# A second copy of the V projection's input, and gate-weight transposes placed earlier, in a fused transformer block

### Which function is being tuned?

```python
h = layernorm(x) * (1 + ca) + sa
q, k, v = split(rmsnorm(h) * norm_w @ [Wq, Wkv])          # 16 heads of 64
sim = tanh(headnorm(q) @ headnorm(k).T / 50) * 50 / 8
x = x + ga * (softmax(sim) @ v) @ Wo
h = layernorm(x) * (1 + cb) + sb
s = sigmoid(h @ router.T)                                  # top 2 of 4 groups, top 4 of 16 experts
combine = top4(s + bias) weights of s, normalised, * 2.5
x = x + gb * (sum_e combine[e] * down_e(silu(gate_e(h)) * up_e(h)) + shared(h))
```

### What does the change do?

The input of the projections is kept once (hQ) instead of for two batches in turn; ScalarE copies both its parts to a second pair of tiles (hV) at the end of slot 7, and the V projection reads hV. GpSimd now waits for the last QK projection of the batch before it overwrites hQ. In slot 8 the four transposes of the routing weights, and the wait for them, move from behind the scores to before the QK projection, and VectorE's copy of their result moves from step 4 to step 3 of its slot, ahead of the V eviction.

```diff
-        hX = [[sb(f"hX{a}{i}", [P, SEQ], F32R) for i in range(2)] for a in range(2)]
+        hQ = [sb(f"hQ{i}", [P, SEQ], F32R) for i in range(2)]
+        hV = [sb(f"hV{i}", [P, SEQ], F32R) for i in range(2)]
...
                     if h == 3 and batch(b + 1):
 
-                        if b >= 1:
-                            hold(pool, v_ps, HEADS * b)
+                        if live(b, h, 12):
+                            hold(pool, qk_ps, HEADS * b + h + 13)
                         pool.wait_ge(hQ_up, b + 2)
-                        nc.gpsimd.tensor_tensor(hX[(b + 1) % 2][1][:], aux[:], upQ, ALU.subtract).then_inc(hQ_rdy, 1)
+                        nc.gpsimd.tensor_tensor(hQ[1][:], aux[:], upQ, ALU.subtract).then_inc(hQ_rdy, 1)
...
-                        nc.scalar.activation(hX[(b + 1) % 2][0][:], upQ, ACT.Copy).then_inc(hQ_hi, 1)
+                        nc.scalar.activation(hQ[0][:], upQ, ACT.Copy).then_inc(hQ_hi, 1)
...
                     tanh(b, h, 1)
+                    if h == 7 and batch(b + 1):
+
+                        if live(b, h, 8):
+                            act.wait_ge(v_ps, HEADS * b + h + 9)
+                        act.wait_ge(hQ_rdy, b + 2)
+                        for part in range(2):
+                            nc.scalar.activation(hV[part][:], hQ[part][:], ACT.Copy).then_inc(hV_rdy, 1)
...
+                    if h == FFN0 + 1 and batch(c):
+
+                        pe.wait_ge(cs_rdy, b)
+                        for t in range(NT):
+                            last = nc.tensor.transpose(C16[0:2 * E, t * P:(t + 1) * P],
+                                                       cs[:, t].rearrange("p a e -> p (a e)"), ident16[:])
+                        last.then_inc(ct_ps, 1)
                     if h == 2 and batch(c):
                         output_projection(b, 6, PAIRS)
...
-                        mm3(proj_banks(b)[0][:], part(hX[(s + 12) // HEADS % 2], slice(i * P, (i + 1) * P)),
+                        mm3(proj_banks(b)[0][:], part(hQ, slice(i * P, (i + 1) * P)),
...
+                        if h == 8:
+                            pe.wait_ge(hV_rdy, 2 * (b + 2))
...
-                        mm3(proj_banks(b)[1][:, 0:GW], part(hX[(s + 8) // HEADS % 2], slice(i * P, (i + 1) * P)),
+                        mm3(proj_banks(b)[1][:, 0:GW], part(hV, slice(i * P, (i + 1) * P)),
...
-                    if h == FFN0 + 1 and batch(c):
-
-                        pe.wait_ge(cs_rdy, b)
-                        for t in range(NT):
-                            last = nc.tensor.transpose(C16[0:2 * E, t * P:(t + 1) * P],
-                                                       cs[:, t].rearrange("p a e -> p (a e)"), ident16[:])
-                        last.then_inc(ct_ps, 1)
                     if ffn and tile:
                         spread(b, tile)
...
-                    if h == FFN0 + 1 and p == 4:
+                    if h == FFN0 + 1 and p == 3:
                         dve.wait_ge(ct_ps, b)
                         V.tensor_copy(cT_sb[0:2 * E, :], C16[0:2 * E, 0:SEQ]).then_inc(cT_rdy, 1)
```

More of the change, by code:

```diff
@@ L326, in block_kernel @@
         qk_ev = sem("qk_ev")
+        hV_rdy = sem("hV_rdy")
         v_ev = sem("v_ev")
```

### What does the profiler show before the change?

The page is one execution under the profiler, slowest core; times in us unless marked ns, Lnnn a source line. Parts: engine busy times, 40 slices in busy tenths (PEclk is TensorE's granted clock), DMA queues, the critical chain, the costliest instruction groups (busy, mean ns, idle before and its releaser), DMA issues. The chain is left out here.

```text
span 1199.5 us, 26406 instructions
## 1 busy us (share of the span) xinstructions
PE 1008.8 (84%) x10284; PEld 678.6 (57%) x10284; DVE 891.2 (74%) x1903; ACT 923.3 (77%) x1290; POOL 925.3 (77%) x673
## 2 busy tenths in 40 slices
PE   2568878889998899989998899989998899968867
PEld 1335545556665666556665666556665666555544
DVE  4865677678777888778777888778777888776746
ACT  1479888788888898788888898788888898776611
POOL 2688999699878997799878997799878998875200
PEclk9778998989999999999999999999999999989979
DMA  5001000100000000100000000100000000100000
GB/s 196 0 19 28 19 19 19 37 19 20 19 28 19 20 19 20 45 19 19 19 27 19 19 20 19 45 19 19 19 19 19 19 19 19 37 19 19 1 18 10
DMA packets 19644, 30.09 MB, mean 25 GB/s; under 512 B 2112, under 2 KB 14400, under 8 KB 19392
## 3 DMA queue, kind: packets, MB, share of 16 engines
q1 hardware_dynamic: 19520, 28.40, 8.7%
HBM read 9.52 MB, written 2.10 MB: 10 GB/s over the span
## 5 line engine op out<-in xcount | busy, mean ns | idle before, releaser
L427 POOL TENSOR_SCALAR ph<-pr 128x2048 f16<-128x2048 f32 x128 | 243.4, 1901 | 150.6 <-ACT pr L478 150.5
L1046 DVE TENSOR_TENSOR pl<-pr,ph 128x2048 f16<-128x2048 f32 x128 | 335.5, 2621 | 10.8 <-POOL ph L427 10.8
L478 ACT ACTIVATE pr<-pr 128x1024 f32<-128x1024 f32 x256 | 271.3, 1061 | 0.0
L469 ACT ACTIVATE pr<-S 128x1024 f32<-128x1024 f32 x256 | 261.3, 1021 | 8.9 <-PE S L619 6.9
L618 PE MATMUL S<-QK 128*128 128x512 f16 x512 | 199.6, 390 | 47.1 <-ACT pr L469 39.2
L649 PE MATMUL O<-Vh,ph 128*128 128x65 f16 x2048 | 209.6, 198 | 5.6 <-DVE O_sb L1059 5.6
L651 PE MATMUL O<-Vh,pl 128*128 128x65 f16 x2048 | 209.8, 197 | 0.0
L650 PE MATMUL O<-Vl,ph 128*128 128x64 f16 x2048 | 209.8, 196 | 0.0
L649 PEld LDWEIGHTS O<-Vh,ph 128*128 128x128 f16 x2048 | 194.0, 100 | 15.6 <-issue 9.8
L650 PEld LDWEIGHTS O<-Vl,ph 128*128 128x128 f16 x2048 | 193.0, 101 | 12.2 <-issue 3.7
L619 PE MATMUL S<-QK,KS 128*128 128x512 f16 x512 | 196.9, 385 | 0.0
(11 more groups left out here) (205 smaller groups left out, 1995.5 us busy)
## 6 DMA issues: line engine op xcount, KB each, us to landing
KS<-QK SPq DMA_DIRECT2D x64, 256.0 KB, 3.3
x_in<-in_x SPq DMA_DIRECT2D x8, 256.0 KB, 2.9
x<-in_x SPq DMA_DIRECT2D x8, 256.0 KB, 3.5
out<-hb SPq DMA_DIRECT2D x8, 256.0 KB, 2.8
pr<-in_wqkv SPq DMA_DIRECT2D x1, 1536.0 KB, 8.9
OT<-in_wg SPq DMA_DIRECT2D x1, 576.0 KB, 11.1
OT<-in_wu SPq DMA_DIRECT2D x1, 576.0 KB, 12.0
wd_sb<-in_wd SPq DMA_DIRECT2D x1, 576.0 KB, 12.9
```

The lines of the kernel that those rows point to most:

```text
L427: nc.gpsimd.tensor_scalar(ph[:, h % 2].rearrange("p a q -> p (a q)"), pr[:, h % 2].rearrange("p a q -> p (a q)"), 1.0, 0.0, ALU.mult, ALU. ...
L469: nc.scalar.activation(pr[:, k, 2 * u:2 * u + 2, :], (S[:, 0:2, :], S[:, 0:3:2, :])[u], ACT.Tanh, scale=QSCALE * QSCALE / SOFTCLAMP).then_ ...
L478: nc.scalar.activation(half, half, ACT.Exp, scale=SOFTCLAMP * DH ** -0.5).then_inc(exp_d, 1)
L1046: V.tensor_tensor(pl[:, h % 2], pr[:, h % 2], ph[:, h % 2], ALU.subtract).then_inc(plo_rdy, 1)
```

### How long did it take before?

| | before |
|---|---|
| median of 3 runs (lowest, highest) | 1201.22 us (1197.34, 1206.37) |
| the profiled execution, its time | 1201.22 us |
| its span | 1199.5 us |
| granted TensorE clock, mean | 0.958 |
| PE busy | 1008.8 us (84%) |
| DVE busy | 891.2 us (74%) |
| ACT busy | 923.3 us (77%) |
| POOL busy | 925.3 us (77%) |

### Did it help?

Run time went up by 1.1%.

| | before | after |
|---|---|---|
| median, us (lowest, highest) | 1201.34 (1197.34, 1206.37), 4 runs | 1214.85 (1212.73, 1215.84), 4 runs |
| span of the profiled execution, us | 1199.5 | 1207.8 |
| mean granted TensorE clock in it | 0.958 | 0.966 |

The change makes the kernel slower: ratio 1.0108, 95% interval 1.0088 to 1.0128, or 13.5 us of median. The profiled execution after (1209.52 us) is the fastest of the 14 executions of its kernel.

The account below looks back on a forecast made before the run. The prediction took TensorE to set the pace over most of a batch, about 8.4 us a head. It summed 1201 + 5.6 (seven batches) + 2 (copies in the first batches) = 1209 us, 8 times in 10 between 1202 and 1216.

Parts of the forecast that it names:

- TensorE would stand until the weights are written and start the projection 2.4 us late: Slot 8, before the QK projection: TensorE waits for the gate weights until 410.1 and starts the projection at 410.45, 2.4 us late.
- Of that, 0.8 us a batch would stay: Slot 8: spread matmul starts at 414.3 instead of 413.51; its 1.27 us stand goes, 2.4 us came in ahead, 0.8 us stays.
- The ScalarE copies end inside the stand and add nothing: End of head 7: two ScalarE copies, about 1.2 us a batch, end while TensorE stands for the gate weights, adding nothing.
- The 2 us given to them in the first batches: First batches, where no transposes hide the ScalarE copies: the copies add about 2 us to the total.
- Seven batches: The 0.8 us left per batch is paid in seven batches, 5.6 us in all, with a range of 3 to 11.
- GpSimd's new wait costs nothing: GpSimd's wait for the last QK projection costs nothing: its split follows its 1.9 us cast, when that projection is over.
- The way to the other side: VectorE writes the weights before the projection is due; seven 1.27 us waits go and, with copies hidden, the time is 1193 us.

### Why the kernel became slower, and how far the prediction was right

The main cause is that the gate-weight transposes were put ahead of the QK projection in slot 8, about 2.4 us before VectorE has the weights ready. TensorE stands there in each of seven batches (16.9 us in all), and everything behind it in the slot is late. With this move alone the kernel took 1211.4 us against 1202.3 before, and slots 7 to 9 of batches 1 to 6 took 13.8 us longer in the profile, just as much as with the whole change; the change as a whole took 1214.9 us, 1.0108 times the kernel before.

The prediction was 1209 us, within 1202 to 1216; the time is inside, but the loss of 13.5 us was forecast as 8, and a loss of over 1% was given 28%, one within 1% 68%. Step by step:

- **TensorE would stand until the weights are written and start the projection 2.4 us late.** Right: the wait measured 2.43 us, and the projection began 4.22 us behind the slot's first transposes instead of 1.80, so 2.42 us late. In the trace before, the weights were written at 410.08 and the projection was due at 408.04.
- **Of that, 0.8 us a batch would stay, as the spread matmul (which spreads the gate weights over the expert's rows) loses its old wait of 1.27 us.** This is the step that failed: the term was mis-sized. Where the clock stayed up, slots 7 to 9 took 1.8 us more. Two parts were left out. The prediction let the spread matmul start when VectorE's gated product ends, at about 414.3 (its own terms add up to 414.15; the product ended 8.05 us behind the slot's first transposes, which is 414.29 in the times of the trace before). But VectorE's copy of the transposed weights still sits behind that product in the order of the changed kernel, so a wait of 0.43 us stayed, and the spread matmul came 1.25 us late. And VectorE's large subtraction behind it, delayed, began while a GpSimd instruction still ran: it took 2.79 us where it had taken 2.29, and slot 9 became longer by the same 0.5. With the copies alone, without the moved transposes, it took 3.05 us and slot 9 was 0.8 longer; where it took 2.29 us, slot 9 kept its old length. That the one makes the other was not tried by itself. With VectorE's copy put ahead of the gated product the three slots took 1.1 us more than before, still 0.3 above the 0.8.
- **TensorE's clock.** The prediction had no term for it. Behind the stand the granted clock fell to about half in four of six batches, where matmuls of 0.40 us took 0.63, and did not fall in the other two behind an equal stand. With ten filler matmuls put into the stand it stayed at 1.00 in all of them, and the three slots lost 3.1 us less. The Trainium skill, "TensorE: Matmul & The Clock Gate", section "Part 1: The HAM clock gate", says that activity releases the throttle; the traces with and without filler agree with that. It also says that the monitor's counting runs freely and does not restart with the kernel; that fits equal stands with unequal ends, but no run here shows the counting itself.
- **The ScalarE copies end inside the stand and add nothing.** Right for the slots around the stand in the six batches that have both: with the move alone and with both halves, slots 7 to 9 sum to 167.8 and 167.7 us. Left alone, without the stand, the copies cost 1.1 us a batch (1208.2 us, 1.0051 times before). The 2 us given to them in the first batches are not shown. Slot 7 of batch 0 became 1.0 us longer, but with the copies alone batch 0 began 1.1 us later and took 122.35 us from its first QK eviction to that of batch 1, against 122.36 before. With the whole change it began 0.3 us later and took 119.1, and with the move alone, without copies, it took 119.6, so that other differences there are larger than such a term.
- **Seven batches.** Six lost time. In batch 7, with no QK projection behind the transposes, the slot took 10.3 us before and after.
- **GpSimd's new wait costs nothing.** Right: its idle time ahead of that instruction is 15.6 us once, at the start, as before, and none later.
- **The way to the other side**, weights ready before the projection is due and 1193 us: it did not happen; the weights came 2.3 to 2.4 us after TensorE was ready for them, every time.

In the sum, six batches with the clock up would lose 10.7 us (measured with the filler), and 3.1 for the clock make 13.8; the forecast had 7 times 0.8, and 2. That 13.8 us lies so near the 13.5 of the medians is in part chance, as the spans of the two profiled executions differ by 8.3 us only.

What stays open: why batches 2 and 5 of the profiled execution kept their clock, and how much the clock's falls in the other slots differ between executions. Slots 4 and 5 of the six batches alone differ by 3.5 us between the two profiles. And the medians of the move alone, of the filler and of the earlier VectorE copy lie 3.4, 5.8 and 6.6 us below that of the whole change, where slots 7 to 9 show 0, 3.1 and 1.9; the changed kernel was timed in another series than these three, and the rest is not explained.

### What carries over to other kernels?

Before an instruction is moved earlier on an in-order engine, read when its input is written, and compare that with the start of what it will now stand in front of: a wait of 1.27 us at the end of a slot was traded for one of 2.43 us at its head and 0.43 left at its end, and two other engines' chains hung on the head. When a producer's work moves, move its consumer's place in the third engine's order too, or part of the old wait stays. And two costs that fall into the same stand are paid once: undoing one of them alone (the copies here) gives nothing back in those slots.

### What did the runs show of the hardware?

A stand of 2.43 us was enough for TensorE's granted clock to fall to the 1.2 GHz level behind it (0.53 to 0.54 over 3.4 us in batches 1 and 3, 0.50 in batch 4; in batch 6 it fell about 1 us after the stand, 0.50 over 3.2 us), and the same stand left it at 1.00 in batches 2 and 5. Where it fell, slot 8 took 12.4 to 12.5 us from its first transposes to those of slot 9 in three batches and 11.9 in batch 6, instead of 11.1; but in the three the large subtraction met no GpSimd instruction, and slot 9 was 0.5 us shorter. So beside its own length the wait cost 0.8 us net in each of four batches, and ten useless matmuls in it, 2.32 us together, took 3.1 us off slots 7 to 9 of the six batches.

In slot 8 VectorE's subtraction of 128x2048 elements took 2.29 us when no GpSimd instruction was running at its start, and longer when one was. All rows are of batch 2, with the clock up; slot 9 is taken from its first transposes to those of slot 10:

| kernel | GpSimd instruction still to run, us | subtraction, us | slot 9, us |
|---|---|---|---|
| before | none | 2.29 | 8.31 |
| VectorE's copy of the weights one step earlier | 0.35 | 2.49 | 8.51 |
| the whole change | 0.64 | 2.79 | 8.82 |
| the copies alone | 0.89 | 3.05 | 9.08 |

Each time the subtraction grew by 0.13 to 0.15 us less than what the GpSimd instruction still had to run. In the kernel before the order is turned: the subtraction had begun 0.07 us ahead, and it was GpSimd's instruction, 1.16 us in the changed kernel, that took 3.24. The Trainium skill, "SBUF — State Buffer", section "SBUF: two separate sides", says that the two engines share a pair of ports as an exclusive lock, which the first to start holds for its whole instruction, when VectorE's instruction has two inputs in SBUF and GpSimd's reads SBUF. The traces agree with it, but for these 0.13 to 0.15 us; no run was made to isolate it.
